# Weight scales from sums of squares, and weights split in pieces, in the prologue of a perceiver layer

**Trace summary.** How to read it: one execution, slowest core, us unless ns; L and a number is a source line. 1 busy time by engine, 2 the same in 40 slices (tenths; PEclk the granted TensorE clock), 3 DMA queues, 4 the chain that set the end, 5 groups by cost and what they waited for, 6 DMA issues and landing times.

```text
span 975.9 us, 24564 instructions
## 1 busy us (share of the span) xinstructions
PE 895.7 (92%) x9284; PEld 504.3 (52%) x9284; DVE 631.6 (65%) x1342; ACT 714.3 (73%) x975; POOL 575.0 (59%) x379
## 2 busy tenths in 40 slices
PE   4699999999999999999999999999999999965496
PEld 3245555555555455555555555555455555555343
DVE  6666766766676667766677666776667767643442
ACT  4588788878888787888778778878688787754231
POOL 2095775867668576685866758577485766550000
PEclk9899999999999999999999999999999999987599
DMA  7069799897998969988696997959889697989586
GB/s 247 1 125 210 145 192 187 149 198 149 202 186 149 183 138 207 172 161 164 118 209 114 179 154 135 196 110 206 121 139 192 111 182 135 160 172 403 204 303 220
DMA packets 497345, 169.14 MB, mean 173 GB/s; under 512 B 460881, under 2 KB 492386, under 8 KB 497250
## 3 DMA queue, kind: packets, MB, share of 16 engines
q1 hardware_dynamic: 497250, 167.70, 84.2%
HBM read 51.92 MB, written 0.13 MB: 53 GB/s over the span
## 4 chain that ended last, share of the span: by engine, by line
PE 62%; issue 10%; ACT 10%; DMA 6%; DVE 6%; POOL 5%; SPq 0%; ACTq 0%; DVEq 0%; POOLq 0%
PE pair L977 61%; ACT late_mem L577 7%; DMA late_mem<-Pall 5%; POOL Pall L498 4%; DMA late_mem<-in_L_ffn_w_dram 1%; ACT Vall L543 1%; POOL late_mem L489 1%; DVE columns L735 1%; DVE Vall L761 1%; DMA late_mem<-in_ctx_dram 1%; DVE pair L807 0%; DVE pair L810 0%; DVE Pall L887 0%; ACT late_mem L538 0%; ACT late_mem L533 0%
## 5 line engine op out<-in xcount | busy, mean ns | idle before, releaser
L977 PE MATMUL pair<-late_mem 128*128 128x448 f16 (+1 forms) x2520 | 533.3, 368 | 9.7 <-DVE late_mem L750 9.3
L498 POOL TENSOR_TENSOR Pall<-late_mem,Pall 128x1792 f16<-128x1792 f32 x112 | 401.7, 3586 | 237.6 <-ACT Pall L607 121.4
L977 PEld LDWEIGHTS pair<-late_mem 128*128 128x128 f16 x2520 | 238.8, 99 | 287.6 <-issue 27.8
L761 DVE SCALAR_TENSOR_TENSOR Vall<-pair,Vall 128x512 f16<-128x512 f32 x196 | 129.0, 687 | 210.1 <-ACT Vall L543 210.1
L577 ACT ACTIVATE late_mem<-pair,negmax,columns 128x896 f32<-128x896 f32 x224 | 233.2, 1096 | 3.6 <-DVE negmax L815 3.4
L538 ACT ACTIVATE late_mem<-pair 128x448 f16<-128x448 f32 x222 | 120.5, 543 | 135.9 <-PE pair L977 134.6
L607 ACT CAST Pall<-late_mem 128x1792 f16<-128x1792 f32 x112 | 191.1, 1706 | 0.1
L977 PEld LDWEIGHTS pair<-Vall,late_mem 128*128 128x128 f16 x4704 | 156.5, 98 | 41.0 <-issue 18.5
L977 PE MATMUL pair<-Vall,late_mem 128*128 128x65 f16 (+1 forms) x4704 | 160.9, 193 | 11.0 <-DMA late_mem<-Pall 6.5
L977 PE MATMUL pair<-late_mem,qT 64*128 64x448 f16 (+1 forms) x1392 | 154.1, 359 | 11.8 <-issue 3.9
L807 DVE TENSOR_REDUCE pair<-pair 128x1 f32<-128x896 f32 x112 | 122.9, 1097 | 38.5 <-PE pair L977 38.3
(11 more groups left out here) (165 smaller groups left out, 381.1 us busy)
## 6 DMA issues: line engine op xcount, KB each, us to landing
late_mem<-in_L_ffn_w_dram SPq DMA_DIRECT2D x18, 1024.0 KB, 11.3
late_mem<-in_ctx_dram SPq DMA_DIRECT2D x14, 896.0 KB, 6.1
early<-in_L_ffn_w_dram SPq DMA_DIRECT2D x10, 1024.0 KB, 6.9
late_mem<-Pall SPq DMA_TRANSPOSE x224, 4.2
early<-in_L_xattn_Wk_dram SPq DMA_DIRECT2D x1, 1024.0 KB, 7.6
early<-in_L_xattn_Wq_dram SPq DMA_DIRECT2D x1, 1024.0 KB, 9.5
early<-in_L_xattn_Wv_dram SPq DMA_DIRECT2D x1, 1024.0 KB, 11.5
Wo_sb<-in_L_xattn_Wo_dram SPq DMA_DIRECT2D x1, 1024.0 KB
```

The costliest lines, as they stand in the source:

```text
L498: pool.tensor_tensor(P_part[b][1], P32[b], P_part[b][0], ALU.subtract).then_inc(plo_ready, 1)
L761: v.scalar_tensor_tensor(value_at(V_lo, half, j, DH), projected(at), KV_SCALE, value_at(V_hi, half, j, DH), ALU.mult, ALU.subtract).then_i ...
L977: return pe.matmul(out_, lhsT, rhs, start=start, stop=stop, skip_group_check=True)
```

**Old kernel.**

| what | value |
|---|---|
| median of 3 runs | 977.06 us (974.71 to 978.75) |
| the profiled execution's own time | 977.7 us |
| its span in the trace | 975.9 us |
| mean granted TensorE clock of it | 0.969 of full speed |
| TensorE busy | 895.7 us (92%) |
| ScalarE busy | 714.3 us (73%) |
| VectorE busy | 631.6 us (65%) |
| GpSimd busy | 575.0 us (59%) |

**Computes.**

```python
q = (layernorm(x) @ Wq)      # 128 x 1024, 16 heads of 64
k = (ctx_1024 @ Wk)          # 12544 x 1024
v = (ctx_1024 @ Wv)          # 12544 x 1024
scores = q @ k.T * 64 ** -0.5          # per head
out = softmax(scores) @ v              # per head
x = x + out @ Wo
x = x + linear_attention(layernorm(x), W_qkv, proj, W_out, b_out)
x = x + top1_experts(layernorm(x), gate_w, w1, w2)
```

**Change tried.**

- The scales of Wq and Wv come from the sum of squares over the whole matrix: ScalarE squares and sums along each partition, TensorE sums over the partitions by a product with ones, and VectorE turns the sum into a power of two in five small steps and inverts it. Wk keeps its maximum (VectorE, then GpSimd's reduction across partitions).
- Wk is split in two pieces, its first 256 columns and the rest, Wv in two halves. The second half of Wv is split on VectorE after the first four value units have been taken.
- A small exponential in ScalarE's queue right after the first square root.
- In the first pair of the first chunk ScalarE takes two of the four value units ahead of the exponentials and two after them; the square of the next chunk stands behind the takes of the keys.
- On VectorE the remaining small steps of the first chunk's scales stand ahead of the low parts of queries and first keys.
- The constants of the scales change with the new bound (query scale, value scale).

The diff, without the columns and semaphores that it declares:

```diff
@@ -51,9 +51,10 @@
 QE = P // CS
 NQ = NE // QE
 CTX_TOP = 2.0 ** 14
-W_TOP = 2.0 ** 14
-Q_TOP = 2.0 ** 7
-KV_SCALE = 2.0 ** -17
+W_TOP = 14
+Q_TOP = 11
+K_SCALE = 2.0 ** -17
+V_SCALE = 2.0 ** -13
 LOG_PSCALE = 11 * 0.6931471805599453
 TINY = 1e-20
 SCALE = DH ** -0.5
@@ -369,6 +373,11 @@
 
         FIRST_VALUES = [(0, j) for j in range(4)]
 
+        WK_COLUMNS = slice(0, 2 * P), slice(2 * P, INNER)
+        WV_COLUMNS = slice(0, BANK), slice(BANK, INNER)
+
+        W_SQUARES = bk(2, 1), bk(3, 1)
+
         block = ctx.enter_context(nc.Block())
 
         @block.sync
@@ -467,13 +476,10 @@
                                base=0, pattern=[[1, P]], channel_multiplier=-1).then_inc(ids, 1)
             pool.iota(iota_i, pattern=[[1, CS]], base=0, channel_multiplier=0).then_inc(ids, 1)
             pool.memset(V_hi[:, :, :, DH:DH + 1], 1.0).then_inc(vone_ready, 1)
-            for n in range(2):
-                pool.wait_ge(amax_ready, n + 1)
-                pool.partition_all_reduce(gmax[:, n:n + 1], amax[:, n:n + 1], P, RMAX).then_inc(gmax_ready, 1)
+            pool.wait_ge(amax_ready, 1)
+            pool.partition_all_reduce(gmax, amax, P, RMAX).then_inc(gmax_ready, 1)
             pool.memset(Oacc[:, :, :], 0.0).then_inc(pool_own, 1)
             pool.memset(bd[:, :, :], 0.0).then_inc(bd_zero, 1)
-            pool.wait_ge(amax_ready, 3)
-            pool.partition_all_reduce(gmax[:, 2:3], amax[:, 2:3], P, RMAX).then_inc(gmax_ready, 1)
             pool.wait_ge(pool_own, 3)
 
             def block_(i, par, last=False):
@@ -536,14 +542,26 @@
             def take_keys(i, k, half):
                 act.wait_ge(proj_ready, unit_no(i, k, half) + 1)
                 nc.scalar.activation(key_slot(k)[0][:, half * PART:(half + 1) * PART], bk(ring_bank(k, half), PART),
-                                     ACT.Copy, scale=KV_SCALE).then_inc(hi_done, 1)
+                                     ACT.Copy, scale=K_SCALE).then_inc(hi_done, 1)
 
             def take_values(n, at, half, j):
                 act.wait_ge(proj_ready, n + 1)
-                nc.scalar.activation(value_at(V_hi, half, j, DH), projected(at), ACT.Copy, scale=KV_SCALE
+                nc.scalar.activation(value_at(V_hi, half, j, DH), projected(at), ACT.Copy, scale=V_SCALE
                                      ).then_inc(hi_done, 1)
 
+            def square_weight(n, w, loaded, spare):
+                act.wait_ge(loaded, 16)
+                nc.scalar.activation(spare.rearrange("p k n -> p (k n)"), w.rearrange("p k n -> p (k n)"), ACT.Square,
+                                     accum_out=w_squares[:, n:n + 1]).then_inc(wsq_done, 1)
+
+            def split_weight(n, part, w, at):
+                nc.scalar.activation(part[:, :, at], w[:, :, at], ACT.Copy, scale=w_scale[:, n:n + 1]
+                                     ).then_inc(whi_ready, 1)
+
             root(0)
+
+            act.wait_ge(ids, 1)
+            nc.scalar.activation(alpha[:, 0:1], ones[:, 0:1], ACT.Exp)
             act.wait_ge(raw_loaded, 16)
             nc.scalar.activation(ctx_part[0], raw.rearrange("p j k -> p (j k)"), ACT.Square, accum_out=chsq
                                  ).then_inc(sq_done, 1)
@@ -551,9 +569,11 @@
             nc.scalar.activation(ctx_part[0].rearrange("p (k j n) -> p j k n", k=KH, j=CT),
                                  raw.rearrange("p j (k n) -> p j k n", k=KH), ACT.Copy, scale=ctx_scale
                                  ).then_inc(ctxhi_ready, 1)
-            act.wait_ge(s_wk, 16)
+            square_weight(0, Wq_sb, s_wq, Wv_part[0])
             act.wait_ge(wscale_ready, 1)
-            nc.scalar.activation(Wk_part[0], Wk_sb, ACT.Copy, scale=w_scale[:, 0:1]).then_inc(whi_ready, 1)
+            for at in WK_COLUMNS:
+                split_weight(0, Wk_part[0], Wk_sb, at)
+            square_weight(1, Wv_sb, s_wv, Wv_part[1])
             act.wait_ge(wscale_ready, 2)
             for n in range(2):
                 act.wait_ge(q_ps, n + 1)
@@ -561,13 +581,13 @@
                                      ).then_inc(qhi_ready, 1)
             for half in range(2):
                 take_keys(-1, HP - 2, half)
+            act.wait_ge(wscale_ready, 3)
+            split_weight(2, Wv_part[0], Wv_sb, WV_COLUMNS[0])
             for n in range(2):
                 act.wait_ge(proj_ready, 3 + n)
                 nc.scalar.activation(KT[1][0][:, n * PART:(n + 1) * PART], bk(FIRST_RING + (2 + n) % RING, PART),
-                                     ACT.Copy, scale=KV_SCALE).then_inc(hi_done, 1)
-            act.wait_ge(s_wv, 16)
-            act.wait_ge(wscale_ready, 3)
-            nc.scalar.activation(Wv_part[0], Wv_sb, ACT.Copy, scale=w_scale[:, 2:3]).then_inc(whi_ready, 1)
+                                     ACT.Copy, scale=K_SCALE).then_inc(hi_done, 1)
+            split_weight(2, Wv_part[0], Wv_sb, WV_COLUMNS[1])
 
             def exps(i, k, par, e):
                 b, h = k % 2, 2 * k + e
@@ -588,15 +608,17 @@
                             take_keys(i, k, half)
                     if k == SPLIT_AT and not last:
                         split_ctx(i + 1)
+                    if first and k == 0:
+                        for n, (half, j) in enumerate(FIRST_VALUES[:2]):
+                            take_values(4 + n, FIRST_RING + (4 + n) % RING, half, j)
                     exps(i, k, par, 0)
                     exps(i, k, par, 1)
-                    if k == 0 and first:
-                        square(i + 1)
                     if first and k == 0:
-                        for n, (half, j) in enumerate(FIRST_VALUES):
+                        for n, (half, j) in enumerate(FIRST_VALUES[2:], 2):
                             take_values(4 + n, FIRST_RING + (4 + n) % RING, half, j)
                         for half in range(2):
                             take_keys(i, k, half)
+                        square(i + 1)
                     if keys:
                         for n, (ahead, half, j) in enumerate(VALUES[k]):
                             if not (last and ahead):
@@ -730,35 +752,44 @@
                     ins = v.tensor_scalar(value_inv[:, par:par + 1], ctx_inv, g_value, None, ALU.mult)
                 ins.then_inc(scale_own, 1)
 
-            def widest(n, w, loaded):
-                dve_.wait_ge(loaded, 16)
-                v.tensor_reduce(amax[:, n:n + 1], w.rearrange("p k n -> p (k n)"), AX_X, ALU.max,
-                                apply_absolute_value=True).then_inc(amax_ready, 1)
-
-            def weight_scale(n, most):
+            def scale_of_widest(n, most):
 
                 dve_.wait_ge(gmax_ready, n + 1)
-                link(v.tensor_scalar(w_tmp[:, 0:1], gmax[:, n:n + 1], TINY, 1.0 / most, ALU.max, ALU.mult))
+                link(v.tensor_scalar(w_tmp[:, 0:1], gmax, TINY, 1.0 / most, ALU.max, ALU.mult))
                 link(v.reciprocal(w_tmp[:, 1:2], w_tmp[:, 0:1]))
                 v.tensor_scalar(w_scale[:, n:n + 1].bitcast(I32), w_tmp[:, 1:2].bitcast(I32), 0x7F800000, None,
                                 ALU.bitwise_and).then_inc(wscale_ready, 1)
                 dve_.wait_ge(wscale_ready, n + 1)
                 link(v.reciprocal(w_inv[:, n:n + 1], w_scale[:, n:n + 1]))
 
-            def split_weight(n, parts, w, done):
+            def scale_of_squares(n, top):
+
+                ints = w_tmp.bitcast(I32)
+                dve_.wait_ge(wsq_ps, n)
+                link(v.tensor_scalar(w_tmp[:, 1:2], W_SQUARES[n - 1], 1e-30, None, ALU.max))
+                link(v.reciprocal(w_tmp[:, 0:1], w_tmp[:, 1:2]))
+                link(v.tensor_scalar(ints[:, 1:2], ints[:, 0:1], 0x7F800000, 1, ALU.bitwise_and,
+                                     ALU.logical_shift_right))
+                link(v.tensor_scalar(ints[:, 0:1], ints[:, 1:2], (127 + 2 * top) << 22, None, ALU.add))
+                v.tensor_scalar(w_scale[:, n:n + 1].bitcast(I32), ints[:, 0:1], 0x7F800000, None,
+                                ALU.bitwise_and).then_inc(wscale_ready, 1)
+                dve_.wait_ge(wscale_ready, n + 1)
+                link(v.reciprocal(w_inv[:, n:n + 1], w_scale[:, n:n + 1]))
+
+            def split_weight(n, parts, w, at, done):
                 dve_.wait_ge(whi_ready, done)
-                v.scalar_tensor_tensor(parts[1], w, w_scale[:, n:n + 1], parts[0], ALU.mult, ALU.subtract
-                                       ).then_inc(wlo_ready, 1)
+                v.scalar_tensor_tensor(parts[1][:, :, at], w[:, :, at], w_scale[:, n:n + 1], parts[0][:, :, at],
+                                       ALU.mult, ALU.subtract).then_inc(wlo_ready, 1)
 
             def take_keys(i, k, half):
                 dve_.wait_ge(hi_done, unit_no(i, k, half) + 1)
                 hi, lo = [key_slot(k)[s][:, half * PART:(half + 1) * PART] for s in range(2)]
-                v.scalar_tensor_tensor(lo, bk(ring_bank(k, half), PART), KV_SCALE, hi, ALU.mult, ALU.subtract
```

(54 more changed lines are left out.)

**After the run.** The edit saved 1.2% of the run time.

| kernel | median, us | range, us | runs |
|---|---|---|---|
| before | 977.31 | 974.71 to 978.75 | 4 |
| changed | 965.02 | 964.61 to 966.61 | 4 |
| ratio changed/before | 0.988 | 95% interval 0.9856 to 0.9904 | |

The change took 12.3 us off (977.31 - 965.02), 1.3%. The profiled execution of the changed kernel took 966.61 us, with a span of 964.9 us and a mean granted clock of 0.973; it was the slowest of its four runs.

What follows compares the result with a forecast made beforehand. The prediction took TensorE to hold the kernel from about 60 us, so only the start could move. A gain of 8.2 us less 0.5 to 1 made about 7.7 us, giving 969.3 us, range 966.0 to 973.5.

Steps and rivals of the forecast that it cites:

- the gain up to the second scores: Start-up: second scores start near 38 us instead of 46.24, put at 8.2 us, table load of 1.28 us included.
- the 0.5 to 1 us to be given back behind them: ScalarE's square of the next chunk and high-part cast, closer to the second scores, cost 0.5 to 1 us.
- the rest of the kernel: From about 60 us to the end: held by TensorE, so the start's gain passes to the end unchanged.
- only the start can move: Whole kernel: TensorE is busy 64.46 of 65 us from 60 to 125, so only the start can gain.
- the first scores would not start earlier: Start-up: first scores end near 26.5 us, no earlier; VectorE does all scale steps before query and key low parts.
- the key projections: Start-up: start about 1 us earlier at best, since the transposed context also has to be there.
- the walk to the second scores: Start-up: half the value weights ready near 26 us, TensorE continues at 26.5 instead of 34.09, second scores near 38.
- a stall of TensorE by the ring of three banks: Before the second scores: VectorE takes values only after its maxima, until about 30 us; exponentials stand between values two and three.
- the sum of 7.7 us: Whole kernel: 8.2 us gained at the start less 0.5 to 1 given back, about 7.7 us.
- The strongest rival: First four head pairs: moved square and split pieces stall the ring, context transposes come late; 979 us, slower at chance 0.03.

**Why the prediction was right in direction and 4.3 us too cautious.**

Forecast were 969.3 us, 966.0 to 973.5 in range, and faster by over 0.5% with a chance of 0.83. Measured were 965.02 us, below the range. The mechanism came as forecast; its price did not. Three terms failed: the gain up to the second scores, put at 8.2 us, was 9.55; the 0.5 to 1 us to be given back behind them was nothing; and the rest of the kernel, put at no change, gave about 2.9 us, the largest miss.

**The main cause, stated outright.** Before, TensorE stood idle for 7.74 us after its first scores, waiting for the low part of the value weights, and then ran part of the eight value and key units at the low clock. The changed kernel has the first half of these weights ready when the first scores end. From the first scores to the second it takes 11.72 us instead of 21.20, with TensorE busy for 11.64 of 11.80 us at a granted clock of 1.00, where it was busy for 13.46 of 21.20 us at 0.84. VectorE's maxima over the scores of the second pair of heads start 9.45 us earlier (38.15 instead of 47.60 us), and the 800 us of work bound by TensorE behind them pass that on.

**No single part carries it.** Put back one at a time in the changed kernel, the maxima over Wq and Wv on VectorE (in place of ScalarE's squares) gave 971.93 us, the late split of the first half of the value weights 971.38, ScalarE's old order (exponentials and square ahead of all value takes) 972.01, and the table load in its old place 967.49. In the profiles these lose 6.2, 5.4, 5.5 and 1.6 us at the second pair, 18.8 in all, twice the 9.45 that there are (two profiles of the changed kernel itself differ by 0.55 us there). Each one alone reopens a wait of TensorE: 5.61 us for the first keys' low parts, 3.85 us for the value weights, 3.77 us for a free bank, 1.57 us for the third value. The first three of these waits also brought the low clock back. The other way round, the early table load alone in the kernel before showed no gain (977.96 against 977.79 us, 95% interval of the ratio 0.998 to 1.0026, which excludes 2.5 us but not 1.3); in its profile ScalarE stood idle for TensorE for 1.24 us in place of the load. The split of the key weights in two pieces and the earlier place of the small scale steps weren't taken out by themselves; what they are worth isn't shown.

**Right: what is bound where.** That the kernel is held by TensorE from 60 us on and passes on what the start gains was borne out: VectorE reaches the second pair's maxima 9.45 us earlier than before, and those of the third chunk 9.41 us earlier. That only the start can move was not (below). That the first scores would not start earlier, because the query and key low parts now stand behind all scale steps, was right in kind: 24.97 against 25.04 us, although the key projections started 1.8 us earlier (18.23 against 20.06 us), and not 1 us at best as forecast.

**Wrong: the walk to the second scores.** The prediction put the end of the first scores at 26.5 us, which held (26.3), and the start of the second near 38, where they came at 36.69 us. That left 11.5 us for eight units, with room for a stall of TensorE by the ring of three banks. They took 10.5: VectorE got through the first maxima by 28.9 us, not 30, and the ring stopped TensorE once, for 0.15 us. The gain to the second scores, which start at 36.69 us and started at 46.24, was 9.55 us, not 8.2.

**Wrong: up to 1 us given back.** ScalarE's square of the next chunk and its cast of the exponentials, now closer to the second scores, were charged with 0.5 to 1 us, of which the sum of 7.7 us holds the smaller figure. From the second to the third scores it is 6.61 us (43.30 - 36.69) against 6.62 before (52.86 - 46.24). Nothing is given back. These two terms, 1.35 and 0.5 us, are 1.8 of the 4.6 us by which the sum of 7.7 fell short of 12.3.

**Missed altogether: about 2.9 us behind 50 us.** The medians differ by 12.3 us, the second pair's maxima by 9.45. Profile against profile it is 1.6 us (928.3 us from there to the end before, 926.7 changed) and, with a second profile of the changed kernel (924.9), 3.4 us. The sum took the rest of the kernel as fixed. It isn't: at the turns of the loop over chunks TensorE waits up to 2.2 us, and after some of the longer waits its clock falls for several microseconds. The profile of before has two such falls (24 matmuls in 6.41 and 6.67 us instead of 5.03), the two profiles of the changed kernel none there. Eight runs of the changed kernel took 964.2 to 966.6 us, at mean clocks of 0.973 to 0.975; thirteen of before took 974.0 to 983.0 us, at 0.960 to 0.972, part of which is the low stretch of the start. So low clock at the turns is part of the difference in the profiles, and probably in the medians. It is not the whole account: the changed kernel's lead, 14.3 us in the last chunk, falls to 11.0 us in the tail. There three waits of TensorE in which it waits for nothing that the profile shows took 1.22, 1.78 and 2.69 us, 5.7 in all, where before they took 2.31, 0.53 and 0.28, 3.1 in all; and the clock was lower (0.89 from 836 to 851 us; 1.00 from 846 to 862 before). Why the changed kernel should have the shorter waits at the loop's turns wasn't tried and stays open. It may be chance of single executions: the kernel before with the early table load alone, whose start is as slow as the old one, had no such fall in its profile and 925.5 us behind the second pair, while two kernels with one part put back had one each.

**The strongest rival** was that the ring of three banks stalls TensorE through the first pairs of heads, behind the moved square and the split pieces, and the kernel takes 979 us. It did not happen, but it is not idle: with the square and the exponentials ahead of the value takes, TensorE did stall for 3.77 us and the kernel lost 7.0 us of the 12.3.

**The clock.** After the wait of 7.74 us before, the first value matmuls of 512 columns started 0.43 us apart, by the weight loads at 34.49, 34.91 and 35.34 us:

```profile
34.49 0.15 PEld L977 LDWEIGHTS pair<-late_mem 128*128 128x128 f16 x1 [0.28 <-issue]
34.91 0.15 PEld L977 LDWEIGHTS pair<-late_mem 128*128 128x128 f16 x1 [0.28 <-issue]
35.34 0.15 PEld L977 LDWEIGHTS pair<-late_mem 128*128 128x128 f16 x1 [0.28 <-issue]
```

The changed kernel's 30 take 6.49 us, 0.22 each. These are the two levels, 1.2 and 2.4 GHz. The Trainium skill, "TensorE: Matmul & The Clock Gate", section "Wait — 56ns, not 53.3ns?", gives 426.7 ns from start to start at 1.2 GHz and 215.7 ns at 2.4 GHz for 512 columns; the traces agree with both.

**The table load.** It takes 1.28 us in every profile, and the exponential starts right behind it: at 33.14 us before, with the load at 31.85. Without the early exponential the changed kernel's second pair came 1.56 us later. The Trainium skill, "ScalarE: Activation LUTs", section "What ACT_TABLE_LOAD costs", has about 1283 ns for the load, as here, and adds a drain of about 1380 ns to each switch; in these traces no such time stands between load and exponential, nor ahead of the load: in the changed kernel the square root before it ends at 3.92 us and the load starts at 3.94.

**What to carry to other kernels.**

When a start-up is a chain through three engines and a small ring of buffers, walk the whole chain at once: here four small repairs each looked like part of the gain, three of them cost half of it or more when taken out (6.4 to 7.0 of 12.3 us), and the one that was tried alone showed no gain. A wait of TensorE of a few microseconds is to be priced with the matmuls behind it too, at the clock that the profile shows after such a wait. What costs is a pass over a whole weight (2.3 us here) in the queue of the engine on whose result TensorE waits: move it to an engine that stands idle then, or split off the piece that is needed first.

**What the runs showed of the hardware that was not expected.**

- GpSimd's reduction across partitions of a single column took 1.16, 2.37 and 0.35 us for its three calls in the kernel before, and 0.77 and 1.84 us for the second and third with the maxima put back in the changed kernel (spans on GpSimd are rough in a profile). Through TensorE, the product with ones took 0.42 and 0.28 us, and in the first case VectorE's first step on the sum began 0.54 us after the product's start (15.84 against 15.30 us).
- ScalarE's square with a sum over 2,048 elements took 1.89 us and 0.19 us for reading the sum, less than VectorE's maximum over the same tile (2.28 us).
- Over all kernels profiled here, waits of TensorE at the loop's turns of 1.85, 1.94, 1.95 and 2.19 us were followed by a lower clock, ones of 1.81 and 1.87 us were not; the length of the wait alone does not part them sharply.
